# Four-layer kernel: the last layer's first norm, transposes and weight transposes moved into the last units of the attention before it, first two chunks of gates by halves

### Which function is being tuned?

```python
x = x + _L3_xattn_ref(_layernorm(x), ctx, ctx, Wq, Wk, Wv, Wd)   # causal attention with rope, 32 heads, 8 key/value groups
x = x + _L3_ffn_ref(_layernorm(x), w1, w2, w3)

# _L3_ffn_ref
dq1, dq2, dq3 = nf4_quant_dequant(w1), nf4_quant_dequant(w2), nf4_quant_dequant(w3)
gate = jnp.einsum('bsd,hd->bsh', x, dq1)       # h runs over 1376
up = jnp.einsum('bsd,hd->bsh', x, dq2)
h = jax.nn.silu(gate) * up
return jnp.einsum('bsh,dh->bsd', h, dq3)
```

### What was edited?

The beginning of E is put into D's last steps. The first half's norm may start when the residual of unit 59 is added; the transposes of x0 to x3 and of the weights of chunks 0, 1 and 2 (w0 to w5) are placed between D's products from step 62 on. So that E's tiles don't lie where D's live ones do, buffers are laid out anew (`PAD`), and the banks of PSUM are exchanged: the turn jobs use two banks that D's projections have left, and the gate products the other six. The first gate product waits with n=5. The order of the first four products becomes (0,0), (1,0), (0,1), (1,1), and the second half's transposes x4 to x7 lie around k1. `FIRST` goes from 22 to 9 and `GATE` from 14 to 0.5; E's first tile loads stand later in SP's list.

```diff
-    GATE, CHUNK, DOWN = 14.0, 11.4, 8.0
+    PAD = 4096
+    GATE, CHUNK, DOWN = 0.5, 11.4, 8.0
     REST = GATE + CHUNK * NH + 6.0
+    order = [(0, 0), (1, 0), (0, 1), (1, 1)] + [(c, half) for c in range(2, NH) for half in (0, 1)]
+    LOADED, NORM, MEANS = -32.0, (-23.0, 0.2), (-20.5, 2.7)
 
     def main_at(c, half):
-        return GATE + CHUNK * c + 0.5 * CHUNK * half
+        return GATE + 0.5 * CHUNK * order.index((c, half))
 
     def weight_at(n):
         m, c = n % 2, n // 2
-        return (0.1, 12.6)[c] + m if c < 2 else main_at(c - 2, 1) + 0.4 + 1.2 * m
+        return -14.0 + 1.6 * n if c < RING else main_at(c - 2, 1) + 0.4 + 1.2 * m
 
     def token_at(b):
-        return 7.0 + 1.2 * b if b < HALF else 14.5 + 1.2 * (b - HALF)
+        return -19.5 + 1.2 * b if b < HALF else 3.5 + 1.2 * (b - HALF)
...
-        FIRST = 22.0
+        FIRST = 9.0
         UNIT = 4.5
 
         def views(kind, n, part):
-            bank = ps[:, 2 * PAIRS + turn_index[kind, n] % TURNS]
+            bank = ps[:, turn_index[kind, n] % TURNS]
...
         def pair(c, half):
-            return (2 * c + half) % PAIRS
-
-        order = [(c, half) for c in range(NH) for half in (0, 1)]
+            return TURNS + 2 * (order.index((c, half)) % PAIRS)
+
         def sync(sp):
-            yield 0
-            before(sp, 5)
-            sp.dma_start(ident[:], ident_dram).then_inc(s_id, 16)
...
             def weights():
+                yield LOADED
+                before(sp, 1)
+                sp.dma_start(ident[:], ident_dram).then_inc(s_id, 16)
                 for n in range(SLOTS):
-                    yield 0
                     load("w", n)
                 for n in range(SLOTS, 2 * NH):
                     yield weight_at(n - SLOTS) + 1
+                    if n == 2 * RING:
+                        before(sp, 5)
                     load("w", n)
 
             def tiles(t, time):
                 yield 0.5
+                before(sp, 5)
                 t.load(sp, 0)
...
         def gpsimd(pool):
             for half in (0, 1):
-                yield (0.5, 9.0)[half]
+                yield NORM[half] + 1.0
                 if half == 0:
-                    before(pool, 5)
+                    before(pool, 1)
...
                 for k, (c, half) in enumerate(order):
                     yield main_at(c, half)
                     r = rows[c]
+                    if k == 0:
+                        before(pe, 5)
...
-                        act.wait_ge(s_pair, 2 * (n // 2 - RING + 1))
+                        act.wait_ge(s_pair, order.index((n // 2 - RING, 1)) + 1)
...
                 for half in (0, 1):
-                    yield 0 if half == 0 else 8.0
+                    yield NORM[half]
                     if half == 0:
-                        before(dve, 5)
+                        before(dve, 1)
+                    before(dve, (3, 5)[half])
...
-    E_AT = D_AT + 640.0
+    E_AT = D_AT + 637.0
```

More of the change, by code:

```diff
@@ L1990, in swiglu @@
         sem = lambda name: held.enter_context(nc.semaphore("e_" + name))
-        hs = sb("hs", [P, 2, NH, 2, TOK], F32R)
-        w12 = sb("w12", [P, RING, 2, 2, K_CH, P], F32R)
-        nat = sb("nat", [P, SLOTS, D])
         silu_g, hid = sb("silu_g", [P, 2, TOK]), sb("hid", [P, 2, TOK])
-        ident = sb("ident", [P, P])
-        norm = [QuadNorm(sb, f"norm{t}") for t in (0, 1)]
-        ps = stack.enter_context(nc.psum_tensor("e_ps", [P, 8, 512], F32))
         with ExitStack() as once:
@@ L2000, in swiglu @@
             pt = SharedTiles(nc, once, held, "e_pt_", codes, *shared)
+            pad = once.enter_context(nc.sbuf_tensor("e_pad", [P, PAD], F32))
             xn_ring = once.enter_context(nc.sbuf_tensor("e_xn", [P, HALF, D], F32))
@@ L2003, in swiglu @@
         w3 = sb("w3", [P, 2, NH, D], F32R)
+        w12 = sb("w12", [P, RING, 2, 2, K_CH, P], F32R)
+        nat = sb("nat", [P, SLOTS, D])
+        ident = sb("ident", [P, P])
+        norm = [QuadNorm(sb, f"norm{t}") for t in (0, 1)]
+        hs = sb("hs", [P, 2, NH, 2, TOK], F32R)
+        ps = stack.enter_context(nc.psum_tensor("e_ps", [P, 8, 512], F32))
         s_in, s_id, s_turn, s_high, s_low = [sem(f"in{i}") for i in range(SLOTS)], sem("id"), sem("turn"), sem("high"), sem("low")
@@ L2091, in turns @@
                     if t == 0:
+                        before(pe, 1)
                         pe.wait_ge(s_id, 16)
@@ L2118, in gates @@
                     for m in (0, 1):
-                        i = product(pe, ps[0:r, 2 * pair(c, half) + m], [[w12[:, c % RING, m, a, kc, 0:r] for a in (0, 1)] for kc in range(K_CH)],
+                        i = product(pe, ps[0:r, pair(c, half) + m], [[w12[:, c % RING, m, a, kc, 0:r] for a in (0, 1)] for kc in range(K_CH)],
                                     [[xnT[:, a, kc, TOK * half:TOK * (half + 1)] for a in (0, 1)] for kc in range(K_CH)])
@@ L2131, in downs @@
                     half, j = divmod(b, HALF)
-                    product(pe, ps[:, b % (2 * PAIRS)], [[hs[0:rows[c], a, c, half, j * P:(j + 1) * P] for a in (0, 1)] for c in range(NH)],
+                    product(pe, ps[:, TURNS + b % (2 * PAIRS)], [[hs[0:rows[c], a, c, half, j * P:(j + 1) * P] for a in (0, 1)] for c in range(NH)],
                             [[w3[0:rows[c], a, c] for a in (0, 1)] for c in range(NH)]).then_inc(s_down, 1)
@@ L2157, in hidden @@
                         act.wait_ge(s_hid, k - 1)
-                    act.activation(silu_g[0:r, k % 2], ps[0:r, 2 * pair(c, half)], ACT.Silu).then_inc(s_silu, 1)
+                    act.activation(silu_g[0:r, k % 2], ps[0:r, pair(c, half)], ACT.Silu).then_inc(s_silu, 1)
                     yield main_at(c, half) + 7.0
@@ L2179, in norms @@
                 for half in (0, 1):
-                    yield 0 if half == 0 else 8.0
+                    yield NORM[half]
                     if half == 0:
-                        before(dve, 5)
+                        before(dve, 1)
+                    before(dve, (3, 5)[half])
                     norm[half].statistics(dve, [resid[:, HALF * half + j] for j in range(HALF)])
                     norm[half].means(dve).then_inc(s_means, 1)
-                    yield (2.0, 10.0)[half]
+                    yield MEANS[half]
                     dve.wait_ge(s_root, half + 1)
@@ L2188, in norms @@
                         b = HALF * half + j
-                        yield token_at(b) if half else 6.5
+                        yield token_at(b) - 0.7 if half else MEANS[0]
                         if half:
@@ L2207, in hidden @@
                         dve.wait_ge(s_hlow, k - 1)
-                    dve.tensor_tensor(hid[0:r, k % 2], ps[0:r, 2 * pair(c, half) + 1], silu_g[0:r, k % 2], ALU.mult).then_inc(s_hid, 1)
+                    dve.tensor_tensor(hid[0:r, k % 2], ps[0:r, pair(c, half) + 1], silu_g[0:r, k % 2], ALU.mult).then_inc(s_hid, 1)
                     yield main_at(c, half) + 7.6
@@ L2231, in results @@
                     dve.wait_ge(s_down, b + 1)
-                    dve.tensor_tensor(resid[:, b], ps[:, b % (2 * PAIRS)], resid[:, b], ALU.add).then_inc(s_x, 1)
+                    dve.tensor_tensor(resid[:, b], ps[:, TURNS + b % (2 * PAIRS)], resid[:, b], ALU.add).then_inc(s_x, 1)
             yield from in_order(norms(), turns(), hidden(), signed_tiles(), shared_tiles(), results())
```

### What does the profiler show before the change?

One profiled execution on the slowest core, in us unless ns is written; L12 is line 12 of the kernel. 1 busy time (PEld: TensorE's weight loads), 2 busy tenths in 40 slices (PEclk: granted clock), 3 DMA queues, 4 the chain that ended last, 5 costly groups with the idle time before them and its releaser, 6 DMA issues.

```text
span 2047.9 us, 26033 instructions
## 1 busy us (share of the span) xinstructions
PE 1790.2 (87%) x8645; PEld 1458.0 (71%) x8645; DVE 1471.5 (72%) x2533; ACT 1071.9 (52%) x2556; POOL 1066.2 (52%) x941
## 2 busy tenths in 40 slices
PE   5666899999999999887776799999999999778879
PEld 3444677888788788665454588888888888667757
DVE  5665599989989985576443688888888888647740
ACT  2444487777778775531334255555554544345620
POOL 4657265655655654533423376776866832026620
PEclk7997899999999999997777899999999999889879
DMA  3002111211121120300002111111111110101020
GB/s 118 6 0 79 51 42 47 67 47 52 50 65 47 47 62 22 88 24 1 0 0 77 47 32 37 53 37 37 52 37 37 43 40 1 48 26 62 29 71 36
DMA packets 54133, 88.05 MB, mean 43 GB/s; under 512 B 9008, under 2 KB 15792, under 8 KB 53744
## 3 DMA queue, kind: packets, MB, share of 16 engines
q1 hardware_dynamic: 54000, 86.39, 13.9%
HBM read 75.62 MB, written 10.75 MB: 42 GB/s over the span
## 4 chain that ended last, share of the span: by engine, by line
PE 25%; issue 19%; DVE 18%; POOLq 14%; POOL 11%; ACT 8%; DVEq 4%; DMA 1%; ACTq 0%; SPq 0%
POOLq L284 8%; DVE b_st_u L211 6%; POOLq L282 5%; PE d_ps_job L66 3%; PE a_ps L66 3%; PE c_ps L66 3%; PE e_ps L66 3%; DVEq L212 3%; PE d_ps_o L66 3%; PE b_ps_job L66 3%; POOL d_roped L996 2%; PE b_ps_o L66 2%; ACT b_st_sign L192 1%; PE d_ps_s L66 1%; POOL d_pt_sign L281 1%
## 5 line engine op out<-in xcount | busy, mean ns | idle before, releaser
L66 PE MATMUL b_ps_o<-b_wo,b_oT 128*128 128x512 f32 x768 | 190.3, 397 | 20.2 <-DVE b_oT L1243 20.2
L66 PE MATMUL d_ps_o<-d_wo,d_oT 128*128 128x512 f32 x768 | 190.6, 397 | 9.8 <-DVE d_oT L1242 9.8
L66 PE MATMUL b_ps_job<-xnT,b_wq 128*128 128x512 f32 x768 | 192.9, 405 | 4.6 <-DVE b_qT L1243 4.5
L66 PE MATMUL d_ps_job<-xnT,d_wq 128*128 128x512 f32 x768 | 193.3, 404 | 2.3 <-DVE d_rot_b L1252 2.3
L996 POOL TENSOR_TENSOR d_roped<-d_rot_a,d_rot_b 128x512 f32<-128x512 f32 x80 | 104.6, 1307 | 163.2 <-DVE d_rot_b L1252 163.2
L281 POOL TENSOR_SCALAR b_pt_sign<-b_pt_sign 128x512 f32<-128x512 f32 x112 | 81.2, 725 | 207.2 <-ACT b_pt_sign L273 197.1
L66 PEld LDWEIGHTS b_ps_o<-b_wo,b_oT 128*128 128x128 f32 x768 | 145.3, 191 | 56.3 <-DVE b_oT L1243 26.3
L211 DVE SCALAR_TENSOR_TENSOR b_st_u<-b_st_sign,b_st_u 128x512 f32<-128x512 bf16 x182 | 176.7, 971 | 9.1 <-issue 0.4
L66 PEld LDWEIGHTS d_ps_o<-d_wo,d_oT 128*128 128x128 f32 x768 | 143.1, 188 | 47.7 <-DVE d_oT L1242 15.4
L66 PEld LDWEIGHTS b_ps_job<-xnT,b_wq 128*128 128x128 f32 x768 | 145.0, 194 | 36.0 <-issue 6.2
L66 PEld LDWEIGHTS d_ps_job<-xnT,d_wq 128*128 128x128 f32 x768 | 143.2, 192 | 33.6 <-issue 3.3
(11 more groups left out here) (359 smaller groups left out, 4421.2 us busy)
## 6 DMA issues: line engine op xcount, KB each, us to landing
b_raw<-in_wq_dram SPq DMA_DIRECT2D x32, 256.0 KB, 2.7
b_raw<-in_wo_dram SPq DMA_DIRECT2D x32, 256.0 KB, 2.7
d_raw<-in_wq_dram SPq DMA_DIRECT2D x32, 256.0 KB, 2.7
d_raw<-in_wo_dram SPq DMA_DIRECT2D x32, 256.0 KB, 2.7
e_nat<-dequantized SPq DMA_DIRECT2D x30, 256.0 KB, 3.0
b_st_v<-in_quantized_dram SPq DMA_DIRECT2D x13, 256.0 KB, 3.0
dequantized<-b_st_u SPq DMA_DIRECT2D x13, 256.0 KB, 2.8
a_ctx_in<-in_ctx_dram SPq DMA_DIRECT2D x8, 256.0 KB, 5.2
```

What stands on the lines that cost most here:

```text
L66: i = pe.matmul(out, a, b, start=first and t == 0, stop=last and t == len(terms) - 1)
```

### How long did it take before?

| | |
|---|---|
| runs | 2053.82 us median of 3 (2051.24 to 2055.74) |
| profiled execution, its own time | 2049.73 us |
| profiled execution, span | 2047.9 us |
| mean granted TensorE clock | 0.933 of full speed |
| busy: PE, DVE, ACT, POOL | 1790.2, 1471.5, 1071.9, 1066.2 us |
| D's last residual add ends | 1774.2 us after the span's start |
| first gate product of E starts | 1791.0 us |
| first POOL sum of E's tiles | 1826.4 us |
| w3's first transpose | 1965.2 us |
| first down product | 1980.4 us |

### Did it help?

The kernel now needs 0.6% less time.

The changed kernel takes 2040.87 us (median of 4 runs, 2038.81 to 2045.54) against 2054.07 us of the kernel before beside it: a ratio of 0.994, 95% interval 0.9919 to 0.9962. 2042.7 and "faster" were forecast.

A forecast was written before the change was run, and what follows sets the result against it. It took POOL's tile sums to set the end, gates 4.0 us behind. D ends 13.5 us later, yet POOL's first sum comes 11.1 earlier with 133.6 unchanged: 2053.8 - 11.1 = 2042.7 us, own range 2039 to 2046, wider 2035.5 to 2050.

The forecast's parts named there:

- D's steps: Last attention steps: transposes and waiting in turn make D end 13.5 us later than 1774.2, at 1787.7.
- o(63) ... 3.05: Last o product in D: runs from 1783.95 to 1787.0, after which the last residual add ends at 1787.7.
- 2.4 us: Clock fall in PE's hole before x0: without it D would end about 2.4 us earlier, forecast 2040.2.
- k0 and the second half: Start of E: k0 at 1787.75 takes 5.7, k1 7.2; POOL's first sum at 1815.3, 11.1 us earlier.
- The gates: Gate products: PE's lag is taken up in waits and 4.0 us of slack; POOL's stretch stays 133.6 us.
- rival B: Gates stretch: POOL waits 0.4 us more in each of 13 waits, 5.2 us in all; 2048, chance 0.17.
- The end: Whole kernel: 11.1 us earlier, so 2038.6 against the profiled execution and 2042.7 against the median.
- SP's order and loads: SP's changed load order costs nothing; a load 2 us late would make D end as much later.
- A: More gain: D ends some 3 us nearer its lower bound, or POOL's waits shrink; 2037, chance 0.20.
- C: No gain: transpose groups make neighbours wait for low parts, D ends at 1798, 24 us later; 2053, chance 0.07.
- D: As a rival: clock stays at half until stage D's end, 16 us more; 2059, chance 0.05; decides from 1803.

The follow-up runs named there:

- `warm`: Changed kernel plus 34 transposes of the identity, result unread, on PE between t(61) and x0: 2040.94 us, 0.9942 to the kernel before.
- `w45_first65`: Changed kernel with the transposes of w4 and w5 placed behind x7 and FIRST 6.5 instead of 9: 2034.4 us, 0.9917 to the kernel before.
- `best`: Changed kernel with w4 and w5 behind x7, FIRST 6.5 and 34 unused identity transposes before x0: 2036.31 us, 0.9903 to the kernel before.
- `before_first195`: Kernel before with only FIRST changed, 19.5 instead of 22, nothing in D changed: 2046.73 us, 0.9956 to the kernel before.
- `x0_behind_o60`: Changed kernel with the transposes of x0 and x1 one place later in PE's list, behind o(60): 2041.66 us, 0.9925 to the kernel before.

### Why was the prediction right, point by point?

- **D's steps.** Mask of unit 62: at 4.54 (1764.56 in DVE's timeline), and 1.49 before, so 3.05 later (forecast 2.9). x0 at 7.2 (7.0), o(60) 3.80 long (3.8), o(61) at 17.3 (17.6), o(62) at 24.3 (24.7), o(63) at 30.4 (30.7). D's end: 14.7 later, 13.5 forecast, so 1.2 off: 1.56 in the length of o(63), less the 0.4 by which it starts early.
- **The term that was mis-sized** is "o(63) ... 3.05" in D's sum. It took 4.61, 1.56 more. I let the clock fall only once, in the hole that I saw, and did not look at the second pause, 1.9 us. `warm` shows that the fall before x0 has to do with it: with that one prevented, the same pause does nothing. But in `w45_first65` the fall before x0 is there and o(63) takes 3.06 behind a pause of 1.40, so the pause counts as well. Which history exactly lets the clock fall is open. The prediction's "2.4 us" for the first fall is not what its own terms give (0.9 for x0 and x1, 0.75 for o(60)); `warm` and `best` have it at 1.6 and 1.7.
- **k0 and the second half.** k0 at 35.7 (34.5) takes 5.74 (5.7); k1 7.75 (7.2); `e_hs` of k0 at 56.9 (55.8); POOL's first sum 10.0 earlier (11.1). The error of D's sum is carried on: k0 starts 1.2 late, k1 0.8, since the turns between them were a little quicker than laid out, and k1's own 0.55 comes on top. k0 itself gains only 2.0 us: 14.7 lost in D against 16.7 of seam saved.
- **The gates.** The stretch is 134.2 (133.6), so rival B falls here: the waits of POOL for ACT are 26.6 us in 13 waits by the view of waits, against 25.8. What B rested on did happen, without the price: DVE's sums (L211) took 1187 ns on average, not 1063. That the slack covers PE's lag held (4.4 us left).
- **The end.** The w3 transposes come 9.7 earlier. The down products take 62.9 instead of 64.4 us, which I had not forecast; the windows show full clock from 1983.7, 6 us in, where before it was 1986.4, also 6 us in, but with 0.90 against 0.62 in the 2 us ahead. That is 0.56 us; the rest of the 1.5 stays open. So errors cancel: POOL's first sum 1.1 late and its stretch 0.6 long against 1.5 in the down products. That -10.9 stands so near to -11.1 is luck to that extent.
- **SP's order and loads** cost nothing, as forecast: PE's timeline puts no wait between t(61) and k0 down to a DMA.
- **The other rivals.** A wanted D's end nearer the lower bound; it is 1.2 beyond the forecast. C and D fall: C wanted D's end 24 us later, D wanted it at 49.8 (1803), and it is at 35.7. The clock is back within o(60), as argued from k0; but it did fall once more at a gap, which is D's mechanism on a small scale and which the argument against D had not seen.
- **What the argument missed** is not a term but the question. I took POOL's first sum as the consequence of k0 and the gates' beginning. It also hung on an entry in DVE's list, w4 ahead of the tiles. `before_first195` gets 10.0 of the 10.9 us with one number in the traces (by the times 0.9956 against 0.994 and 0.9934, with intervals that overlap). Overlap and FIRST don't add up: both move POOL's start. Among the settings tried the gates end at 192.2 at best with the overlap and at 200.6 at best without it, and the down products at 272.9 against 281.5. What the overlap alone is worth is not shown: no run separates it from the tiles' new place in DVE's list.

### What carries over to other kernels?

When the chain that ended last runs through one engine's stretch of fixed length, look first at what stands ahead of the stretch's first instruction in every engine's list, and try to move that alone, before moving work across a stage. A stage filled with another's short hand-offs can lose nearly as much as the seam gives back (14.7 of 16.7 us here); fill it only as far as the last hand-off still waits for nothing new, and then see which limit comes next. If the profiled executions of two kernels differ ahead of the change, count from a common instruction.

### What did the runs show of the hardware?

- The clock fell to 0.50 inside products that stand behind short pauses: o(61) in `x0_behind_o60` (4.59) and o(63) in the changed kernel (4.61, against 3.05 at full clock) ran in part at half clock behind pauses of 1.94 and 1.90 us. The Trainium skill ("TensorE: Matmul & The Clock Gate", section "What's actually happening") has the throttled clock as the default that activity releases; the traces agree with that (0.50 in the hole before x0, 1.00 again from 1772 on, with PE at work). They add that a pause of 1.9 us was followed by a fall in one history and not in another (`warm`: 3.07 behind the same 1.90).
- 34 transposes without use, 3.88 us of PE's idle time, kept the clock at 1.00 and brought D's end 3.1 us forward, of which 1.5 was a second fall that went with the first. In a kernel that had no second fall they brought 1.7 us, and 0.7 at the end, since x6 and k1 then took 1.1 us more at the low clock.
- The code ahead of s(62), nearly the same in all 14 traces, took 1753.2 to 1762.2 us. That is almost as much as the whole effect studied here, while the 280 to 291 us behind it repeated within 0.1 and 0.4 us in the two kernels that were traced twice.
